# Four transformer layers on one core: finer steps between two interleaved streams, and the gated experts' weighing in two halves of the queries

### Which function is being tuned?

```python
def reference(x, ctx, weights):
    x = x + xattn0(layernorm(x), ctx)   # causal attention to ctx
    x = x + ffn0(layernorm(x))          # 8 experts 128-512-128, ReLU, two a token
    x = x + xattn1(layernorm(x), ctx)   # attention without a mask
    x = x + ffn1(layernorm(x))          # 8 experts 128-512-128, exact GELU, two a token
    x = x + layer2(layernorm(x), ctx)   # self attention (causal), attention to ctx, dense FFN 128-512-128,
                                        # each followed by a layernorm
    x = x + gated(layernorm(x))         # 8 experts, each a 16-head self attention; two a token are weighted:
                                        # router = linear, layernorm, relu, linear, softmax, top 2
    x = x + xattn3(layernorm(x), ctx)   # rotary, windowed attention (64 back)
    x = x + ffn3(layernorm(x))          # 8 experts 128-256-128, silu(gate) * up, two a token
    return x

def gated(x):                           # for every expert e of 8
    p = softmax(q_e(x) @ k_e(x).T * scale)
    out += (p @ v_e(x)) @ ow_e.T * gate_e(x)
```

### Which lines change?

The steps are divided finer on every engine: an attention's score-and-weigh part has 14 steps and no longer 8, a round of the gated attention five and no longer two, a tile of a mixture three and no longer one, and the two turns at the start of a pair are a step each. Work within one stream keeps its order on TensorE; the costs and delays given to `choose_order` are spread over the new steps, some of which are empty. The other engines' generators get the same names in the same order, with their work placed among them. Apart from that, in the gated attention the weighing (`weigh`) of one block of 128 queries is two matmuls with 64 columns of weights each, for the two halves of the queries, which write the two halves of the bank's partitions; the expert routers' logits are computed in four strips of 32 tokens, and the gated router's first product in two halves. The number of multiply-adds is the same. The diff, cut to its core (POOL, ACT and SP get the same new step names):

```diff
@@ -36,13 +36,13 @@
 
-STEPS = 2 * NB + 4
+STEPS = 14
 
 HP = H // 2
 HE = P // 2
-GATED_STEPS = 2 * (HP + 3)
+GATED_STEPS = 5 * (HP + 3)
 
...
@@ -388,11 +388,15 @@
                         mm = nc.tensor.matmul(ps[:, n * NT:(n + 1) * NT], W(weight), src[:], start=True, stop=True)
                     filled(mm, *k, what)
 
-                def by_token(k, what, weight, src, n, rows_=P):
+                def by_token(k, what, weight, src, n, rows_=P, wide=P):
+
                     ps = open_bank("g", *k, what)
                     for b in range(NB):
-                        mm = nc.tensor.matmul(ps[:, b * n:(b + 1) * n], src[0:rows_, seq(b)], weight,
-                                              start=True, stop=True)
+                        for at in range(0, P, wide):
+                            mm = nc.tensor.matmul(ps[at:at + wide, b * n:(b + 1) * n],
+                                                  src[0:rows_, b * P + at:b * P + at + wide], weight,
+                                                  start=True, stop=True)
                     filled(mm, *k, what)
 
                 def keys_values(k, key, value, rot=False):
...
@@ -407,7 +411,7 @@
                     if w.new("weights_in", 16 * n_loads):
                         pe.wait_ge(sem["weights_in"], 16 * n_loads)
                     taken(*t, "tT")
-                    by_token(t, "logits", router[:, ROUTERS[tail_layer(t[2])], :], attT[s], NE)
+                    by_token(t, "logits", router[:, ROUTERS[tail_layer(t[2])], :], attT[s], NE, wide=32)
 
                 def ranks(t):
 
...
@@ -492,22 +496,28 @@
                     more = 0.0 if mask is None else 0.25
                     scores(0, 0)
                     yield "unit", 0.35 + more, 0.0
+                    scores(0, 2)
+                    yield "unit", 0.4 + more, 0.0
                     if tail is not None:
                         tail_logits(tail)
-                    scores(0, 2)
-                    yield "unit", 0.4 + more, 1.2
+                    yield "unit", 0.1, 1.2
                     scores(1, 0)
-                    yield "unit", 0.45 + more, 0.4
+                    yield "unit", 0.45 + more, 0.0
+                    yield "unit", 0.0, 0.4
                     scores(1, 2)
+                    yield "unit", 0.45 + more, 0.0
                     scores_t(0)
-                    yield "unit", 2.9 + 2 * more, 0.6
+                    yield "unit", 2.45 + more, 0.6
                     if tail is not None:
                         ranks(tail)
+                    yield "unit", 0.2, 0.0
                     weigh(0)
-                    yield "unit", 1.2, 0.0
+                    yield "unit", 1.0, 0.0
                     scores_t(1)
+                    yield "unit", 2.5 + more, 0.0
                     turn_sums(0)
-                    yield "unit", 3.0 + more, 0.8
+                    yield "unit", 0.5, 0.8
+                    yield "unit", 0.0, 0.0
                     weigh(1)
                     yield "unit", 1.1, 0.9
                     turn_sums(1)
...
@@ -566,13 +577,15 @@
                     for n in range(TILES + 2):
                         if n < TILES:
                             turn_rows(n)
+                        yield "tile", 0.1, 0.0
                         if 1 <= n <= TILES:
                             first(n - 1)
+                        yield "tile", 0.95, 0.0
                         if n >= 2:
                             second(n - 2)
 
                         done = layer == 3 and n == TILES + 1
-                        yield "tile", 1.05 + 0.24 * n_hid, LAST_WAIT if done and s == 0 else 0.3
+                        yield "tile", 0.24 * n_hid, LAST_WAIT if done and s == 0 else 0.3
 
                 def gated_attention(k):
                     def keys(p):
...
@@ -632,16 +645,17 @@
                             ps = open_bank("g", *k, "o", p, b)
                             for c in range(4):
                                 j, i = c // 2, c % 2
-                                mm = nc.tensor.matmul(ps[:, c * (HE + 1):(c + 1) * (HE + 1)],
-                                                      ex[s][:, 2 * (p % 2) + i, 2 * b + j, :], ev[s][:, p % 2, b, i, :],
-                                                      start=True, stop=True)
+                                for part in range(2):
+                                    mm = nc.tensor.matmul(ps[head(part), c * (HE + 1):(c + 1) * (HE + 1)],
+                                                          ex[s][:, 2 * (p % 2) + i, 2 * b + j, head(part)],
+                                                          ev[s][:, p % 2, b, i, :], start=True, stop=True)
                             filled(mm, *k, "o", p, b)
 
                     def turn_mixed(p):
                         pe.wait_ge(sem[f"e_summed{s}"], w.next(f"e_summed{s}", NB))
                         turn(k, mixed[s][:, p % 2], f"mixedT{p}")
 
-                    by_token(k, "r", rw1[:], hT[s], HE)
+                    by_token(k, "r", rw1[:], hT[s], HE, wide=HE)
                     keys(0)
                     yield "router", 0.6, 3.0
                     keys(1)
...
@@ -666,20 +680,23 @@
                     for n in range(HP + 3):
                         if n < HP:
                             scores(n)
+                        yield "gated unit", 0.9 if n < HP else 0.0, 0.0
                         if 3 <= n + 1 < HP:
                             keys(n + 1)
                         if 1 <= n <= HP:
                             scores_t(n - 1)
-                        yield "gated unit", 2.7 if 1 <= n < HP else 1.8 if n == HP else 0.5, 0.3
+                        yield "gated unit", 1.8 if 1 <= n <= HP else 0.5, 0.3
                         if 2 <= n + 1 < HP:
                             queries(n + 1)
+                        yield "gated unit", 0.45 if 2 <= n + 1 < HP else 0.0, 0.0
                         if 2 <= n <= HP + 1:
                             weigh(n - 2)
+                        yield "gated unit", 1.4 if 2 <= n <= HP + 1 else 0.0, 0.0
                         if 2 <= n < HP:
                             values(n)
                         if n >= 3:
                             turn_mixed(n - 3)
-                        yield "gated unit", 3.6 if 2 <= n < HP else 2.5 if n <= HP + 1 else 0.3, 0.3 if n <= HP else 1.5
+                        yield "gated unit", 0.8 if 2 <= n < HP else 0.2, 0.3 if n <= HP else 1.5
                     taken(*k, "wtsT")
                     if w.new("bias_in", 1):
                         pe.wait_ge(sem["bias_in"], 1)
...
@@ -704,9 +721,10 @@
                     keys_values(k, "L0k", "L0v")
                     yield "kv", 0.9, 2.0
                     turn_normed(k, 4)
+                    yield "turn", 0.25, 0.0
                     if tail is not None:
                         tail_turn(tail)
-                    yield "turns", 0.5, 0.6
+                    yield "tail turn", 0.25, 0.6
                     yield from attention(k, 0, "L0q", "L0o", tail=tail)
                 yield from last_tail((s, PAIRS - 1, "A"))
                 yield from mixture((s, "M", 0))
...
@@ -999,10 +1022,10 @@
                             if n == 1:
                                 pool.wait_ge(sem[f"combined{s}"], w.next(f"combined{s}"))
                             fetch(coming, n - 1, back[s], f"gathered{s}")
-                        if next_norm and n == 2:
+                        if next_norm and n == 4:
                             root()
-                        if tail is not None and 4 <= n < 4 + 2 * NB:
-                            send(tail, n - 4)
+                        if tail is not None and 7 <= n < 7 + 2 * NB:
+                            send(tail, n - 7)
                         if rooted and n == STEPS - 1:
                             root()
                         yield "unit"
...
@@ -1634,26 +1677,32 @@
                         split(qm, qf).then_inc(sem[f"split_ready{s}"], 1)
                     yield "unit"
                     maxima(0, 2)
+                    yield "unit"
                     if tail is not None:
                         gates_in(tail)
                     yield "unit"
                     maxima(1, 0)
+                    yield "unit"
                     if coming is not None:
                         come(coming)
                     yield "unit"
                     maxima(1, 2)
+                    yield "unit"
                     yield "unit"
                     if tail is not None:
                         tail_rows(tail)
                         if tail[2] == "C":
                             gates_again()
                     yield "unit"
+                    yield "unit"
+                    yield "unit"
                     divide(0)
                     if done is not None:
                         done(0)
                     yield "unit"
                     if tail is not None:
                         tail_shares(tail)
```

(30 more changed lines are left out.)

14 lines of the change are left out of this document (10 added, 4 removed).

### What does the profiler show before the change?

The page is one execution under the profiler, slowest core; times in us unless marked ns, Lnnn a source line. Parts: engine busy times, 40 slices in busy tenths (PEclk is TensorE's granted clock), DMA queues, the critical chain, the costliest instruction groups (busy, mean ns, idle before and its releaser), DMA issues.

```text
span 3492.0 us, 69527 instructions
## 1 busy us (share of the span) xinstructions
PE 2814.0 (81%) x27122; PEld 2005.8 (57%) x27122; DVE 1989.3 (57%) x6643; ACT 1331.0 (38%) x3064; POOL 632.5 (18%) x847
## 2 busy tenths in 40 slices
PE   5777797966687897898898897987988988987953
PEld 2344475744376774565664664664764755655743
DVE  3545445456644445666666766667667666765532
ACT  2333343433365663333333333333333334334521
POOL 1111212223321111111111112111121111111043
PEclk8777798987698999898898998998999989998977
DMA  7200264710163640000000000000000000003455
GB/s 255 109 17 17 93 207 127 219 31 25 49 206 120 211 124 6 7 3 10 6 4 12 3 5 12 1 9 9 3 9 8 3 9 4 3 5 105 133 162 152
DMA packets 146676, 217.63 MB, mean 62 GB/s; under 512 B 20392, under 2 KB 99248, under 8 KB 146224
## 3 DMA queue, kind: packets, MB, share of 16 engines
q1 hardware_dynamic: 134064, 188.00, 17.2%
q0 software_dynamic: 12288, 25.19, 2.3%
HBM read 160.03 MB, written 53.08 MB: 61 GB/s over the span
## 4 chain that ended last, share of the span: by engine, by line
PE 55%; DVE 21%; ACT 11%; issue 5%; another core or an unknown queue 4%; SPq 2%; POOL 1%; DMA 1%; POOLq 0%; DVEq 0%; ACTq 0%
PE bank L462 5%; ACT ex L1166 5%; PE bank L388 5%; DVE mx L1628 4%; PE bank L553 4%; PE bank L470 4%; PE bank L635 4%; PE bank L394 4%; PE bank L561 4%; PE bank L617 3%; PE bank L480 3%; PE bank L379 3%; PE bank L434 2%; PE bank L448 2%
## 5 line engine op out<-in xcount | busy, mean ns | idle before, releaser
L1166 ACT ACTIVATE ex<-bank 128x512 f32<-128x512 f32 x896 | 476.1, 600 | 696.2 <-PE bank L470 433.3
L1628 DVE TENSOR_REDUCE mx<-bank 128x4 bf16<-128x512 f32 x640 | 406.9, 684 | 110.9 <-PE bank L434 63.1
L978 POOL TENSOR_TENSOR rstd<-vare,power 128x2 f32<-128x2 f32 x192 | 136.4, 710 | 1425.1 <-DVE vare L1419 1425.1
L1620 DVE RECIPROCAL rden<-bank 128x16 f32<-128x16 f32 x160 | 41.1, 257 | 438.7 <-PE bank L489 317.1
L462 PE MATMUL bank<-qm,kf 32*128 32x512 f32 x1280 | 227.6, 774 | 74.1 <-ACT ex L1166 49.4
L1045 POOL TENSOR_TENSOR oT<-oT 128x128 f32<-128x128 f32 x256 | 117.9, 461 | 916.5 <-DVE oT L1747 915.9
L448 PE MATMUL bank<-km,qb 32*128 32x512 bf16 x640 | 146.4, 455 | 162.0 <-DVE mx L1628 49.8
L553 PE MATMUL bank<-qm,expert 128*128 128x128 f32 x1872 | 261.4, 284 | 15.9 <-DMA expert<-in_moe 8.0
L388 PE MATMUL bank<-hT,wproj 128*128 128x256 f32 x736 | 246.1, 431 | 22.9 <-ACT hT L1125 11.9
L987 POOL DMA_INDIRECT sent<-tail_tok,pos x192 | 189.9, 989 | 388.5 <-DVE pos L1556 344.0
L553 PEld LDWEIGHTS bank<-qm,expert 128*128 128x128 f32 x1872 | 239.0, 200 | 25.6 <-issue 12.7
(11 more groups left out here) (206 smaller groups left out, 4948.9 us busy)
## 6 DMA issues: line engine op xcount, KB each, us to landing
expert<-in_moe SPq DMA_DIRECT2D x78, 578.0 KB
expert<-in_moe SPq DMA_DIRECT2D x78, 512.0 KB
expert<-in_moe SPq DMA_DIRECT2D x78, 384.0 KB
sent<-zeros SPq DMA_DIRECT2D x8, 2560.0 KB, 12.8
ex<-sent SPq DMA_DIRECT2D x234, 64.0 KB, 3.7
answered<-qm SPq DMA_DIRECT2D x234, 64.0 KB
ctxT<-ctx_kept SPq DMA_DIRECT2D x32, 128.0 KB
wproj<-in_wproj SPq DMA_DIRECT2D x1, 3072.0 KB
```

Source lines behind the costliest of these rows:

```text
L1166: give(nc.scalar.activation(ex[s][:, i], ps[:].rearrange("p (i q) -> p i q", i=4), ACT.Exp, scale=SCALE), *key)
L1628: give(nc.vector.tensor_reduce(mx[s][:, b, HB * i:HB * i + HB], ps[:].rearrange("p (i k) -> p i k", i=HB), AX.X, ALU.max), *k, "s", b, i)
```

### What were the times without the change?

| | before |
|---|---|
| time, median of 3 runs | 3499.43 us (3489.49 to 3506.74) |
| profiled execution, its own time | 3493.83 us |
| its span | 3492.0 us |
| mean granted TensorE clock | 0.875 |
| PE busy | 2814.0 us, 81% of the span |
| PEld busy | 2005.8 us, 57% |
| DVE busy | 1989.3 us, 57% |
| ACT busy | 1331.0 us, 38% |
| POOL busy | 632.5 us, 18% |

### What was expected?

The prediction took TensorE to bound the kernel, with 678 us of idle time over the span. It summed 3499 - 54 (finer steps) + 10 (halved weighing) = 3455 us, with a range of 3385 to 3525 us.

### Faster or slower?

Slower: a run takes 1.5% more time than it did.

The changed kernel takes 3555.89 us (median of 10 runs, 3543.64 to 3561.17) beside 3502.32 us for the kernel before on the same chip (10 runs): the ratio is 1.0147, with a 95% interval of 1.0123 to 1.0171. It is 54 us slower.

What follows compares the result with a forecast made beforehand.

Steps and rivals of the forecast that it cites:

- The sign: Whole kernel: faster, 3455 us from 3499; chances 0.60 faster by over 0.5%, 0.19 within 0.5%, 0.21 slower by over 0.5%.
- both terms of the sum: Whole kernel: -54 us for finer alternation of the two streams and +10 us for the gated weighing in halves.
- finer steps: Order of both streams: no work removed, but TensorE's waits hidden behind shorter pieces of the other stream; -54 us.
- halved weighing: Gated attention's weighing on TensorE: no work removed, two half loads slightly dearer; +10 us, a third of the slower bound.
- the weight load and not the 65 moving columns sets the pace: Gated weighing's matmuls: the load takes 120 ns, the matmul 119 ns, and the length of the stream hardly matters.
- the straight line: Gated weighing's loads: between 9 columns (24 ns) and the whole load (120 ns), two loads of 64 columns take 137 ns.
- a bound of +35 us: Gated weighing: 17 ns more, times 2048, if halves do not overlap; as much less possible if they do.
- the other stream, let in at more places: Both streams' order: scores, exponentials and sums of one hide behind shorter pieces of the other, shortening TensorE's waits; -54 us.
- 8% of the idle time: TensorE's 678 us of standing still: only about 8% counted, as short pieces hide less and streams share banks; -54 us.
- The forecast's way to the slower side: Whole kernel: halves cost 35 us, finer alternation gives nothing back; 3535 us. Slower by over 0.5% had chance 0.21.

### Why was the prediction wrong?

**The sign was wrong, and both terms of the sum had the wrong sign.** 3455 us was forecast (3385 to 3525) and 3556 measured: finer steps for -54 us and halved weighing for +10 us. Measured each by itself, the new steps (with their costs and the work that moved with them) took 3605 us beside 3493 us before, and the halves with the old steps took 3445 us.

**The halved weighing: forecast +10 us, at most +35, measured -47.** That the weight load and not the 65 moving columns sets the pace was read rightly. The step that failed was the straight line from a load of 9 columns (24 ns) to one of 128 (120 ns), which gave two halves 137 ns and a bound of +35 us; the sum took a third of it, put at 10 us (it is 12). In the trace after, 4096 loads of 64 columns are busy for 131.8 us, 32 ns each, and a pair of half matmuls takes up 149.8/2048 = 73 ns where the whole one took 119. The loads overlap: one lasts 138 ns on average and takes up 32. The Trainium skill, "TensorEngine Tiling (Array Packing)", Key Properties, states that different tiles can load weights and multiply in parallel; this trace agrees. The Trainium skill's "TensorE: Matmul & The Clock Gate", LDWEIGHTS, gives a load time in proportion to its columns; an estimate from that page leaves two halves as dear as one whole, and the trace differs: a pair of loads takes up 64 ns where the whole one took up 120. Of the 102 us of work that TensorE lost with the halves and the old steps, 47 came out as time; the rest came back as idle time. Halving also let the order be told a shorter cost: with the halves, the old steps and the weighing's cost 0.95 lower, the kernel took 3403 us, 43 less again. With the old steps, then, the halves and the cost that goes with them are worth 90 us.

**The finer steps: forecast -54 us, measured +113.** The step that failed was that the other stream, let in at more places, hides more of TensorE's waits: 8% of the idle time was taken as recoverable, with no look at which wait each new place would shorten. With the finer steps alone TensorE's idle time rose from 678 to 747 us and its busy time by 47 us. In the whole change the idle time rose to 809 us, with 66 us less work.

**The main cause of the measured outcome is the new division of steps, with the work that moved with it.** Against the kernel with the same halves, the same cost of the weighing and the old steps (3403 us) the change (3556 us) is 153 us slower (1.5% above the kernel before, where the other is 2.6% below); its trace has 56 us more busy time on TensorE for the same 30002 matmuls (2748.2 less 2692.0) and 95 us more idle (808.9 less 714.1). The granted clock is 0.881 of full speed for 0.891. It is not the cost told to the order: with the old cost of the weighing the change took 3571 us. It is not the relative position of the streams: the change lets the second stream fall a whole pair behind the first, but with the second stream held 0.83 of a pair behind, near the 0.85 of the 3403 us kernel, it still took 3556 us. Held so, a pair of layers 2 and 3 takes 259.5 us with the new steps and 239 with the old.

**Where the time stands.** The second stream passes the dense FFN once in each of its eight pairs. It comes there first at 1394 us in the change and at 1364 in the 3403 us kernel, and from the first to the last pass they take 1828 and 1705 us. With each stream kept from switching at the new places inside tiles, gated rounds and attentions, the change took 3491 us; the first pass came at 1329 us, and the stretch behind it took 1834 us. So these places cost 65 us, all of it ahead of the first pass, where the waits of the experts' first products for ScalarE's exponentials are 25.2 us in the whole trace of the change and 5.5 without them (3.4 in the 3403 us kernel). The 123 us between the first pass and the last are lost with and without them, so no run shows these places to be what costs there. (The 3491 us kernel's order is not that of the old steps either: in each attention the simulation serves neither stream during one delay of 0.8.)

**A wait that only looks like the cause.** Waits of attention scores that end with DVE's row maxima are 49.8 us in the kernel before, 75.8 with the halves and the old steps, and 101.2 in the change. But all idle time ahead of these scores is 162.0, 174.4 and 170.9 us. Waits that ended with the routers' logits are 47.9, 38.2 and 4.0 us, so most of the growth is a new name on old idle time. A likely reason, not tested alone: the change puts the routers' logits on TensorE behind the second pair of scores and no longer ahead of it. The waits of the turns (TensorE's transposes) for normed rows did grow: 36.2, 33.8 and 65.7 us, and 58.0 with the new places kept shut.

**One seam is seen directly, but not in the change.** With the second stream's head start at 80 and the new steps, transposed attention scores come in behind a gated round's scores and wait 50.7 us in all for banks that DVE is still reading; with the old steps at that head start it is 9.6 us, and the times are 3664 and 3447 us. In the change itself this wait is 0.5 us in all.

**What stays open.** The other 88 us between the 3491 us kernel and the 3403 us kernel come from what the first still has of the change: the split turns, the routers' logits behind the scores, the moved work on the other engines, and the order that follows from the new steps and delays. They were not taken apart, and neither were the 56 us of busy time.

**The forecast's way to the slower side** (3535 us: halves dear, finer steps worth nothing) came within 21 us of the time by luck: the halves were a gain and the steps a loss.

### What carries over to other kernels?

In a fixed order over in-order engines, a place where another stream may come in is also a place where it can stand in front of a bank that is still being read (50.7 us in one kernel here) or let products wait for another engine (25.2 us for 3.4); try the division of one kind of step at a time, and read its worth from the idle time of the bounding engine, not from a simulated order (it foresaw 2827 units for the change and 2934 before, 4% less, where the chip took 1.5% more). Keep a change of the arithmetic and a change of the order apart: here one gained 2.6% with its cost told to the order, and the other lost over 4% on top of it. A float32 matmul that was bound by its weight load gained from a split over two halves of the output partitions. Before a grown wait is called the cause, compare all idle time ahead of that group: the name on a wait is that of the releaser that came last, and here it changed while the idle time stayed.

### What did the runs show of the hardware?

- A float32 matmul with 128 columns of weights and 65 moving columns takes up 119 ns; as two with 64 columns of weights, on two halves of the output partitions, 73 ns together. The routers' products with 8 moving columns went from 33.7/192 = 176 ns to 16.8 us for 768 strips, four of which take up 88 ns.
- The order alone moves the time as much as 3%: with the same instructions and only the head start of the second stream in the order's simulation changed (100, 90, 80), the change took 3556, 3584 and 3664 us, and the kernel with the old steps (100, 80) 3403 and 3447 us.
- The granted clock was 0.95, 0.95 and 0.97 of full speed, near the 2.4 GHz level, in three stretches of 300 us of the 3403 us kernel, and 0.91, 0.89 and 0.89 in the same stretches of the change with the second stream held 0.83 of a pair behind, where TensorE was idle for 158 of 900 us and no longer 129. More idle time does not always go with a lower clock: over the whole span the change has 809 us of it at 0.881, and the kernel before 678 us at 0.875.
